# A two-layer graph network: stages reordered, stores issued by SyncE, the node copy paced, three VectorE steps in halves

## What was changed

1. First loop: the three stores of a group (`keep_rows`, `keep_target`, `keep_normed`) move from ScalarE's list to SyncE's. SyncE issues two pieces of the copy per group, between those stores, in place of all 100 ahead of everything.
2. First loop, VectorE: `source_stats(g + 2)` comes before `targets(g - 2)`.
3. Second loop, VectorE: the order of a turn is logits, maxima, weighting, quotients, row search, rescaling, step marks; it was maxima, row search, logits, weighting, step marks, quotients, rescaling.
4. Second loop, VectorE: the weighting, the quotient's product and the addition are each two instructions of two tiles, with a semaphore count each, so TensorE and GpSimd can start at the first half.
5. Second loop, TensorE: the look-up is in two halves, in place of projections between the sums; the last turn and the last two projections, the scores and the maxima come after the sums of the turn. The maxima are transposed from 40 partitions, and no longer multiplied from 128. ScalarE's order follows.
6. SyncE loads the masks two groups ahead, and after the other loads of a turn.

The diff, cut to its core:

```diff
@@ SyncE
-            for k in range(COPIES):
-                copy(k)
-            sp.wait_ge(factor_out, CHUNKS)
-            for j in range(3):
-                load_src(j)
+            for g in range(NG + 5):
+                if there(g):
+                    keep_rows(g)
+                for k in (2 * g, 2 * g + 1):
+                    if k < COPIES:
+                        copy(k)
+                if there(g - 2):
+                    keep_target(g - 2)
+                if there(g - 5):
+                    keep_normed(g - 5)
+                if g == CHUNKS:
+                    sp.wait_ge(factor_out, CHUNKS)
+                    for j in range(3):
+                        load_src(j)
...
-                if j >= 2 and there(j + 1):
-                    load_masks(j + 1)
                 if j % BATCH == 0 and 2 <= j // BATCH + 1 < BATCHES and j >= BATCH:
                     load_carried(j // BATCH + 1)
+                if j >= 1 and there(j + 2):
+                    load_masks(j + 2)
@@ GpSimd
-                if there(j - 4):
-                    pool.wait_ge(result_ready, j - 3)
...
                     if there(j - 4):
+                        if u % 2 == 0:
+                            pool.wait_ge(result_ready, 2 * (j - 4) + u // 2 + 1)
                         scatter(j - 4, u)
@@ VectorE
-                dve.tensor_tensor(out[:, 0:G, :, 0:HID], wh[:, j % R3, :, :, 0:HID],
-                                  out[:, 0:G, :, HID:HW].broadcast_to([P, G, HEADS, HID]), ALU.mult).then_inc(weighted_ready, 1)
+                for h in range(2):
+                    two = slice(2 * h, 2 * h + 2)
+                    dve.tensor_tensor(out[:, two, :, 0:HID], wh[:, j % R3, two, :, 0:HID],
+                                      out[:, two, :, HID:HW].broadcast_to([P, 2, HEADS, HID]), ALU.mult).then_inc(weighted_ready, 1)
...  (quotients: the product and the addition in the same way)
...
+                if there(g + 2):
+                    source_stats(g + 2)
                 if there(g - 2):
                     targets(g - 2)
-                if there(g + 2):
-                    source_stats(g + 2)
...
             for j in range(NG + 3):
+                if there(j - 1):
+                    logits(j - 1)
                 if there(j):
                     maxima(j)
+                if there(j - 1):
+                    weigh(j - 1)
+                if there(j - 3):
+                    quotients(j - 3)
                 if there(j + AHEAD):
                     find_rows(j + AHEAD, 7)
-                if there(j - 1):
-                    logits(j - 1)
-                    weigh(j - 1)
+                if there(j - 1) and j > 1:
+                    rescale(j - 1)
                 if there(j + AHEAD + 1):
                     mark_steps(nth_lookup(j + AHEAD + 1), GE)
-                if there(j - 3):
-                    quotients(j - 3)
-                if there(j - 1) and j > 1:
-                    rescale(j - 1)
@@ TensorE
-                pe.matmul(ps[:, 7, 0:SK], run_max[:, (j - 1) % R3, tile_cols(G - 1)], sh.ident[:, 0:SK], start=True, stop=True)
...
+                for k, block in enumerate(blocks):
+                    last = pe.transpose(ps[:, 7, k * SK:(k + 1) * SK], block, sh.ident[0:SK, 0:SK])
...
-                    if turns and u < G - 1:
+                    if turns and u < 2:
                         turn(j + 1, u + 1)
+                        project(j + 1, u)
+                    if u == 2 and looks:
+                        wait_past(pe, tops_out, j)
+                        pe.wait_ge(next_ready, 1)
+                        look_up(nth_lookup(j + AHEAD), GE, 7, range(0, 2))
+                    if u == 3 and looks:
+                        look_up(nth_lookup(j + AHEAD), GE, 7, range(2, G))
                     if sums:
                         add_carried(j - 2, u)
-                    if turns:
-                        project(j + 1, u)
-                    if u == 1 and there(j + AHEAD):
...
-                        look_up(nth_lookup(j + AHEAD), GE, 7)
-                    if u == 2 and turns:
-                        place_scores(j + 1)
-                        turn_score(j + 1, 0)
-                        turn_score(j + 1, 1)
-                    if u == 3 and there(j):
-                        turn_maxima(j)
+                if turns:
+                    turn(j + 1, 3)
+                    project(j + 1, 2)
+                    project(j + 1, 3)
+                    place_scores(j + 1)
+                    turn_score(j + 1, 0)
+                    turn_score(j + 1, 1)
+                if there(j):
+                    turn_maxima(j)
@@ ScalarE
-                    if u == 0 and there(g - 2):
-                        keep_target(g - 2)
-                    if u == 1 and there(g + 1) and g:
-                        keep_rows(g + 1)
-                    if u == 2 and there(g - 4) and g < NG + 3:
-                        keep_normed(g - 4)
...
                 for u in range(G):
-                    if turns:
-                        if u == 0:
-                            rows_out(j + 1, 0)
-                        if u < G - 1:
-                            rows_out(j + 1, u + 1)
+                    if turns and u < 2:
+                        rows_out(j + 1, u + 1)
+                        projected(j + 1, u)
+                    if u == 0 and there(j - 1):
+                        exponentials(j - 1)
                     if sums:
                         totals_out(j - 2, u)
-                    if turns:
-                        projected(j + 1, u)
-                    if u == 0 and there(j - 1):
-                        maxima_out(j - 1)
-                    if u == 2 and there(j - 1):
-                        exponentials(j - 1)
+                if turns:
+                    rows_out(j + 1, 3)
+                    projected(j + 1, 2)
+                    projected(j + 1, 3)
```

More of the change, by code:

```diff
@@ L597, in load_kept, with keep_rows, keep_target, keep_normed @@
                 sp.dma_start(keep[:, slot], io.keep[j]).then_inc(kept_in[slot], 16)
+            def keep_rows(g):
+                sp.wait_ge(norm0.relu_done, (g + 1) * G)
+                sp.dma_start(by_edge(io.h_rows, g), rows[:, g % D]).then_inc(rows_kept[g % D], 16)
+            def keep_target(g):
+                sp.wait_ge(z_done, g + 1)
+                sp.wait_ge(prod_ready, g + 1)
+                sp.dma_start(io.keep[g], keep[:, g % D]).then_inc(stored[g % D], 16)
+            def keep_normed(g):
+                sp.wait_ge(normz.relu_done, (g + 1) * G)
+                sp.dma_start(by_edge(io.h_rows, NG + g), zh[:, g % 2]).then_inc(zh_kept[g % 2], 16)
             def load_src_row(n, of):
@@ L915, in quotients @@
                 dve.wait_ge(total_out, (j + 1) * G)
-                wait_past(dve, result_ready, j)
+                wait_past(dve, result_ready, 2 * j)
                 dve.reciprocal(inv[:], total[:, j % R3, :, :, HID]).then_inc(result_step, 1)
[L918 to L921, removed]
+                dve.wait_ge(result_step, j * 3 + 1)
+                for h in range(2):
+                    two = slice(2 * h, 2 * h + 2)
+                    dve.tensor_tensor(shared_out[:, two].rearrange("p g (h d) -> p g h d", h=HEADS), total[:, j % R3, two, :, 0:HID],
+                                      inv[:, two].unsqueeze(3).broadcast_to([P, 2, HEADS, HID]), ALU.mult).then_inc(result_step, 1)
                 dve.wait_ge(kept_in[slot], 16 * (j // D + 1))
-                dve.tensor_tensor(target[slot], target[slot], shared_out[:], ALU.add).then_inc(result_ready, 1)
+                for h in range(2):
+                    two = slice(2 * h, 2 * h + 2)
+                    dve.wait_ge(result_step, j * 3 + 2 + h)
+                    dve.tensor_tensor(target[slot][:, two], target[slot][:, two], shared_out[:, two], ALU.add).then_inc(result_ready, 1)
             columns()
@@ L1050, in score_target, with look_up @@
                 last.then_inc(scored, 1)
[L1052 to L1056, removed]
+            def look_up(n, cols, bank, tiles=range(G)):
+                if tiles[0] == 0:
+                    pe.wait_ge(steps_ready, n + 1)
+                    if 2 <= n <= NODE_ROW:
+                        pe.wait_ge(found_step, (n - 2) * 2 + 2)
+                for u in tiles:
                     w = min(P, cols - u * P)
@@ L1060, in look_up @@
                                          delta[:, h], start=(h == 0), stop=(h == 1))
-                last.then_inc(looked_up, 1)
+                if (tiles[-1] + 1) * P >= cols:
+                    last.then_inc(looked_up, 1)
             pe.wait_ge(sh.fc_in, 32)
@@ L1101, in _ @@
                             look_up(n, GE, n % 2)
-                        look_up(NODE_ROW, NG, NODE_ROW % 2)
+                        look_up(NODE_ROW, NG, NODE_ROW % 2, range(1))
             def turn_nodes():
@@ L1150, in turn_maxima @@
                     pe.wait_ge(found_step, (j + AHEAD) * 2 + 2)
```

(65 more changed lines are left out.)

## The computation

```python
h = relu(layernorm(x))
# layer 0, per edge e:
s0, s1 = h[src][:, :64], h[src][:, 64:].reshape(-1, 64, 3)
out0 = alpha * (s0*a0 @ w_00 + inv_sqrt3 * einsum('eim,em,io->eo', s1, a1, w_11))
out1 = alpha * (einsum('ei,io,em->eom', s0, w_01, a1) + einsum('eim,io->eom', s1*a0, w_10))
messages = concat(out0, out1) * (silu(len_emb @ fc_w1 / sqrt(10)) @ fc_w2 * const)
x = x + segment_sum(messages, dst) / 4
# layer 1
h  = relu(layernorm(x))
Wh = einsum('nf,hfd->hnd', h, W)                    # 8 heads of 32
e  = leaky_relu(s1[:, src] + s2[:, dst], 0.2)       # s1, s2: Wh times the halves of a
ex = exp(e - segment_max(e, dst)[dst])
x  = x + segment_sum(ex / segment_sum(ex, dst)[dst] * Wh[src], dst)
```

## Baseline

| | before |
|---|---|
| time, median of 3 runs (lowest to highest) | 1491.9 us (1487.8 to 1515.6) |
| profiled execution: its own time, its span | 1506.2 us, 1503.2 us |
| busy: TensorE (matmul), VectorE, ScalarE, GpSimd | 1296.8, 1050.4, 739.4, 811.8 us |
| stretch 100 to 300 us: matmuls, granted clock, DMA share, GB/s | 1196, 0.84, 0.94, 332 |
| stretch 300 to 600 us | 2039, 0.92, 0.68, 222 |
| stretch 600 to 850 us | 1609, 0.92, 0.58, 190 |
| stretch 920 to 1100 us | 1015, 1.00, 0.48, 150 |
| stretch 1100 to 1300 us | 1102, 0.99, 0.48, 152 |

### Its profile

One profiled execution on the slowest core, in us unless ns is written; L12 is line 12 of the kernel. 1 busy time (PEld: TensorE's weight loads), 2 busy tenths in 40 slices (PEclk: granted clock), 3 DMA queues, 4 the chain that ended last, 5 costly groups with the idle time before them and its releaser, 6 DMA issues.

```text
span 1503.2 us, 26798 instructions
## 1 busy us (share of the span) xinstructions
PE 1296.8 (86%) x8690; PEld 1168.9 (78%) x8690; DVE 1050.4 (70%) x3101; ACT 739.4 (49%) x1917; POOL 811.8 (54%) x799
## 2 busy tenths in 40 slices
PE   4788988889988888888995998889988898898993
PEld 2687988889988888888894887777877787787872
DVE  4767676676777778877843577777777776777774
ACT  4545554555566666666761444343434343344441
POOL 5655544545556566656212546555655665565644
PEclk9989798798898999999986999999999999999997
DMA  7989999996576667666555434444454555354441
GB/s 230 306 299 330 337 350 329 317 333 196 173 232 202 201 215 228 209 205 209 190 181 165 127 94 144 141 129 148 142 159 156 170 168 161 128 172 160 154 148 53
DMA packets 122094, 300.38 MB, mean 200 GB/s; under 512 B 20795, under 2 KB 73674, under 8 KB 120228
## 3 DMA queue, kind: packets, MB, share of 16 engines
q1 hardware_dynamic: 24290, 110.65, 22.3%
q0 software_dynamic: 37680, 95.10, 20.7%
q10 hardware_dynamic: 59986, 92.93, 17.3%
HBM read 190.35 MB, written 167.21 MB: 238 GB/s over the span
## 4 chain that ended last, share of the span: by engine, by line
PE 57%; DVE 15%; DMA 10%; issue 9%; ACT 3%; POOL 2%; SPq 1%; ACTq 1%; DVEq 0%; POOLq 0%
PE psum L1008 12%; PE psum L1024 8%; PE psum L1130 7%; DMA h_rows<-zh 7%; PE psum L1032 6%; PE psum L1059 5%; PE psum L1182 4%; PE psum L1048 3%; DMA scan_mask<-mask_rows 3%; DVE shared_out L919 3%; PE psum L1165 2%; PE psum L1039 2%; PE psum L1022 2%; DVE matched L850 2%; DVE lens_sb L840 2%
## 5 line engine op out<-in xcount | busy, mean ns | idle before, releaser
L650 POOL DMA_INDIRECT keep<-x,own_rows x196 | 218.8, 1116 | 265.1 <-ACT zh L1262 140.8
L650 POOL DMA_INDIRECT rows<-h_rows,from_rows x196 | 192.0, 980 | 258.2 <-DVE keep L923 137.7
L1008 PE MATMUL psum<-keep,prod 128*128 128x128 f32 x1568 | 244.7, 304 | 64.0 <-DVE prod L808 64.0
L1008 PEld LDWEIGHTS psum<-keep,prod 128*128 128x128 f32 x1568 | 211.7, 209 | 69.6 <-DVE prod L808 63.1
L655 POOL DMA_INDIRECT nodes<-keep,end_rows x196 | 204.2, 1042 | 82.9 <-issue 58.5
L650 POOL DMA_INDIRECT rows<-x,src_cols_sb x196 | 193.6, 988 | 76.7 <-issue 76.7
L1130 PE MATMUL psum<-w_c_sb,turned 128*128 128x264 f32 x784 | 210.5, 392 | 0.1
L1024 PE MATMUL psum<-w_b_sb,summed 128*128 128x64 f32 x1176 | 178.8, 293 | 0.0
L1130 PEld LDWEIGHTS psum<-w_c_sb,turned 128*128 128x128 f32 x784 | 150.6, 193 | 26.7 <-ACT turned L1353 1.0
L1024 PEld LDWEIGHTS psum<-w_b_sb,summed 128*128 128x128 f32 x1176 | 162.4, 209 | 0.0
L1353 ACT ACTIVATE turned<-psum 128x256 f32<-128x256 f32 x196 | 75.2, 384 | 176.3 <-PE psum L1122 176.2
(11 more groups left out here) (162 smaller groups left out, 2593.6 us busy)
## 6 DMA issues: line engine op xcount, KB each, us to landing
nodes<-x SPq DMA_DIRECT2D x100, 500.0 KB, 6.0
kept_rows<-keep ACTq DMA_DIRECT2D x49, 768.0 KB, 3.7
keep<-kept_rows SPq DMA_DIRECT2D x49, 768.0 KB, 4.6
h_rows<-rows ACTq DMA_DIRECT2D x49, 512.0 KB, 4.4
h_rows<-zh ACTq DMA_DIRECT2D x49, 512.0 KB, 4.2
lens_sb<-src_rows SPq DMA_DIRECT2D x49, 224.0 KB, 5.0
scan_mask<-mask_rows SPq DMA_DIRECT2D x49, 160.0 KB
rows<-x,src_cols_sb POOLq DMA_INDIRECT x196, 4.4
```

The lines of the kernel that those rows point to most:

```text
L650: pool.indirect_dma_start(into[g % D][:, u], None, table, bass.IndirectOffsetOnAxis(ap=index[:, t:t + 1], axis=0)).then_inc(landed[g % D], 16)
L1008: last = pe.matmul(ps[:, u % 2, tile_cols(c)], prod[:, g % 2, u, tile_cols(c)], sel[g % D][:, u], start=(c == 0), stop=True, skip_group_ch ...
```

## Expected

TensorE was taken to set the pace in both loops, with bubbles waiting for VectorE. Gains of 45 + 25 + 70 = 140 us took 1492 to 1352, rounded down to 1345 us for the clock; range 1275 to 1425.

## Timing with the edit

New time over old: 0.879, so faster.

The changed kernel takes 1315.2 us (median of 4 runs, 1310.6 to 1317.1); the ratio to the kernel before is 0.879 (95% interval 0.872 to 0.887), or some 180 us less. The profiled execution has a span of 1312.4 us, 190.8 less than that of before. The traced execution of the kernel before took 1506.2 us, some 10 us more than its median, so stretches compared between its trace and another are uncertain by about as much.

A forecast was written before the change was run, and what follows sets the result against it.

The forecast's parts named there:

- the statistics' place: First loop, VectorE: statistics put into the wait for messages bring the products earlier; 45 of TensorE's 51 us wait go.
- the paced copy: First loop: matmuls run at 6.8 per us instead of 6.0, about 33 us shorter; some comes back, so 25 us.
- the second loop: Most of TensorE's 61 us wait for the carried rescaling goes, VectorE's masks' wait ends, look-up hides row-search wait; 70 us.
- the clock: Whole kernel: forecast rounded down from 1352 to 1345 us for TensorE's clock, 0.92 with bubbles, 1.00 without copy and stores.
- The halves: Second loop, VectorE: splitting steps in two adds six instruction starts less three, a cost called small.
- the shorter maxima: Second loop, TensorE: shorter maxima add a little to the gain, within the 70 us.
- The first step: Second loop, TensorE: three more projecting steps between one turn's last sum and the next's first help remove most of 61 us.
- The second: Second loop, VectorE: rescaling ahead of the step marks helps remove most of TensorE's 61 us wait for the carried rescaling.
- The forecast's way to a slower kernel: First loop at 6.0 matmuls per us throughout, some 70 us longer; second gives back 30; about 1530 us; slower: chance 0.03.

## Looking back

### Why the prediction was right, and where its steps were not

The forecast was 1345 us (1275 to 1425): 45 us from the statistics' place, 25 from the paced copy, 70 from the second loop, 7 for the clock. The measured time is 1315 us. From trace to trace the first loop lost 98 us and the second 63; the start, the passage between the loops and the end gave another 30 us, of which only the 7 at the end can be counted to a term of the forecast.

**The main cause: in both loops VectorE's list was put in another order, so that its long waits are filled or gone and TensorE gets its input in time.** In the first loop VectorE used to wait for the messages and only then make the source statistics, ahead of the products that TensorE waits for. With the statistics alone put back behind the targets, the changed kernel took 1405.6 us in place of 1315.2, half of the whole gain: TensorE was idle for 34 us more, and busy for 50 us more with the same matmuls, at a granted clock of 0.90 in place of 0.98. In the second loop, where the clock was at 1.00 before the change too, the kernel took 1285 us with TensorE's order put back, and 1429 us with VectorE's order and ScalarE's list put back as well. VectorE waited for ScalarE's exponentials only 10 us in 450 there, so the loss is put down to VectorE's order. It is larger than the 63 us that the loop had gained. The halves, the masks and the shorter maxima stayed as changed there, and what they do in the old orders is open.

**The statistics: sized right, by itself.** Read from VectorE's wait and the eight statistics instructions, the gain was put at 45 us. With the copy ahead and the stores on ScalarE as before, so that in the first loop only the statistics' place was changed, that loop took 639.5 us against 686.6 before: 47 us, 34 of them idle time of TensorE. (The forecast took the loop to be longer than it is: TensorE's wait for the products was 50 us over the whole of it, about what was read between 300 and 800 us.) With the other changes in place the same step is worth 84 us of the loop.

**The copy: the term that was mis-sized.** It was put at 25 us: 6.0 matmuls per us were issued beside the copy and 6.8 behind it, and some of that was expected to come back when the traffic moved to later groups. Of two kernels that differ in the copy alone, the one with all copies ahead took 1375 us and the paced one 1326: 49 us. The 6.8 was itself held down by the wait for the products; with the statistics moved, 7.6 ran per us behind the copy. And nothing came back: between 280 and 600 us the kernel with the copy ahead ran 2,432 matmuls and the one with the copy still under way 2,420. In the changed kernel TensorE ran 7.9 per us from 300 to 600 us with the DMA engines at a share of 0.96, where it had run 6.8 at a share of 0.68. So a high share of the DMA engines was not the limit. With the copy ahead ScalarE waited 24 us in 170 for its stores to land, TensorE was idle for 16 us, nearly all behind ScalarE, and its clock was 0.80; with the copy paced and the stores still on ScalarE, ScalarE has no such wait in the same stretch, at a share of 0.91.

**The gains were worth more together than apart.** Pacing and the moved stores without the statistics' place shortened the first loop by 14 us (686.6 to 673.0), with it by 50 (639.5 to 589.0). While TensorE waits for VectorE in most groups, freer DMA engines are worth little.

**The clock: the other mis-sized term.** It was given 7 us. The first loop's 4,570 matmuls took 612.0 us of TensorE's busy time before and 562.5 after, 49 us at a clock of 0.98 in place of 0.91, as much as the idle time that went; undoing the statistics' place alone brought 50 us of it back. After one wait of 1.1 us the clock was seen at 0.50 for about 10 us, with a sum of eight matmuls at 2.08 us in place of 1.14. So a list of waits shows only the first part of what such a wait can cost. It does not always cost more: in the second loop of the kernel before, TensorE waited 37 times in 500 us for the carried rows, 1.3 us in the mean, and the clock there was 1.00.

**The second loop: the right size, in part by luck.** 70 us were forecast and 63 measured in the loop, 70 with the end. The forecast said that TensorE's wait for the carried rows would go because three projections stand behind the sums, and because rescaling comes ahead of the step marks. The first step failed: with TensorE's old order put back there was still no wait, and the time fell to 1285 us, so TensorE's new order (with ScalarE's list, which follows it) costs 30 us. The second held: with VectorE's old order, quotients and rescaling behind the row search, TensorE waits 65 us in 450 for the carried rows and VectorE 125 us for the look-up. The sizes made up for each other: most of 61 us of TensorE's waiting was to go, and its idle time in the loop fell by 33 (by 53 with TensorE's order put back); the transposed maxima, which were to add a little, go with 275 matmuls and 30 us of its busy time less. No run put the maxima back alone.

**The halves** of the weighting, the product and the addition gained nothing that shows: with these steps whole again the kernel took 1306.6 us, and its second loop 561.5 us against 562.6.

**The forecast's way to a slower kernel** (paced copies keep the DMA engines full and all groups run at 6.0 matmuls per us) had its first half come true, a share of 0.90 over the loop, and not its second, 7.8 matmuls per us.

**What limits the second loop now.** Up to about 905 us it is TensorE, with no idle time and a turn every 11.3 us. GpSimd, which gathers and scatters four tiles each per turn, falls behind meanwhile: its eight instructions of 1.26 us and 0.30 us before each take 12.5 us per turn, with nothing left idle, and from then on more than half of the chain that ended last is GpSimd's. With TensorE's order put back GpSimd needs 11.7 us, and TensorE keeps its 11.3 us per turn without a stop between 750 and 1200 us. That GpSimd is the limit is read from the traces; no run took work from it. The kept rows are loaded only once the scatter from their slot has landed (SyncE waited 313 us in 420 for scatters), and so TensorE and VectorE wait now and then for loads: one load of kept rows was issued at 952.3 us, and TensorE, which had stood before the weighted sums, went on at 957.3.

### What to carry to other kernels

Look at what an engine does between the end of a wait and the result that the next engine needs; work there that doesn't depend on the wait belongs ahead of it. Price a short wait of TensorE by the clock of the microseconds behind it too, as the rows of the kernel show it, and look out for gains in the same loop that are worth more together than apart. Put orders back one at a time: TensorE's new order was a loss of 30 us inside a gain. Spreading a bulk copy over a loop can be free even near full DMA engines, as long as no engine's list stands still for a transfer.

### What the runs showed of the hardware

GpSimd's gathers and scatters took longer beside some VectorE instructions. In the changed kernel, of 253 of them between 800 and 1200 us (from the timelines of both engines, with an overlap of 0.15 us or more), the 33 that ran beside the reciprocal took 2.17 us in the mean and the 33 beside the quotient's product 1.29, while those beside the first scan (49) took 0.99. All 33 beside the reciprocal also ran beside the weighting ahead of it. With TensorE's order put back, 36 ran beside both and took 1.71 us, while 12 that ran beside the weighting and not the reciprocal took 0.99. In the kernel before, GpSimd mostly waited idle during the product and the addition, its 234 instructions took 1.01 us, and the 27 beside the reciprocal 1.12. TensorE's order seems to count by this, since it moves what runs beside what. That is argued from the traces, and no run moved these steps apart.

The Trainium skill (SBUF — State Buffer, section "SBUF: two separate sides") says that VectorE and GpSimd share a pair of ports, which one of them holds for a whole instruction while the other is blocked, for some kinds of VectorE instructions, among them those with two inputs in SBUF against a GpSimd instruction that reads SBUF. The traces agree in part: the quotient's product and the addition are of that kind, and the instructions beside them took 1.29 and 1.39 us, but 38 instructions beside the whole weighting, also of that kind, took only 1.03 us in the kernel before, and the reciprocal, beside which the longest ran, has one input and so is not of that kind.
